# Half of a re-read block split by GpSimd for f32r matmuls

**Trace summary.** The page is one execution under the profiler, slowest core; times in us unless marked ns, Lnnn a source line. Parts: engine busy times, 40 slices in busy tenths (PEclk is TensorE's granted clock), DMA queues, the critical chain, the costliest instruction groups (busy, mean ns, idle before and its releaser), DMA issues.

```text
span 2807.8 us, 23488 instructions
## 1 busy us (share of the span) xinstructions
PE 2566.0 (91%) x8068; PEld 1498.3 (53%) x8068; DVE 2104.3 (75%) x2265; ACT 1142.8 (41%) x1262; POOL 839.0 (30%) x655
## 2 busy tenths in 40 slices
PE   0467989999999999996899999999999999999988
PEld 0123434444445655554577776776767677444444
DVE  5888877666534867558999999999999999333356
ACT  0000000000002655447787888787887877000000
POOL 0000000000000000000555455455455544677770
PEclk9779899999999999999899999999999999999999
DMA  9999988776636455541244344444444444999984
GB/s 366 394 387 414 397 342 331 287 319 279 279 149 230 150 178 182 206 169 68 90 161 163 141 173 150 165 157 142 160 157 164 150 160 175 388 390 389 387 313 133
DMA packets 116981, 662.40 MB, mean 236 GB/s; under 512 B 14208, under 2 KB 31104, under 8 KB 41344
## 3 DMA queue, kind: packets, MB, share of 16 engines
q1 hardware_dynamic: 95776, 627.28, 58.7%
q0 software_dynamic: 10496, 25.18, 2.7%
q10 hardware_dynamic: 10592, 8.46, 0.9%
HBM read 652.48 MB, written 8.39 MB: 235 GB/s over the span
## 4 chain that ended last, share of the span: by engine, by line
PE 46%; issue 35%; POOL 8%; DVE 7%; ACT 3%; DMA 0%; DVEq 0%; POOLq 0%; ACTq 0%
PE pp L826 9%; PE pp L885 9%; POOL rows L608 8%; PE gb L812 7%; PE gb L814 7%; PE gb L813 7%; DVE cand L1084 3%; DVE cand_at L1096 2%; PE pp L880 2%; PE pp L881 2%; PE pp L879 2%; ACT y L671 1%; ACT gb L663 1%; ACT aggT L671 1%; PE gb L770 0%
## 5 line engine op out<-in xcount | busy, mean ns | idle before, releaser
L964 DVE TENSOR_TENSOR acc<-acc,ring 128x2048 f32<-128x2048 f32 x202 | 463.0, 2292 | 153.9 <-DMA ring<-adjb 152.0
L1084 DVE MAX8 cand<-y 128x8 f32<-128x2048 f32 x224 | 511.2, 2282 | 84.7 <-ACT y L671 84.0
L671 ACT ACTIVATE y<-gb 128x1024 f32<-128x1024 f32 x448 | 458.6, 1024 | 277.7 <-PE gb L814 244.7
L663 ACT ACTIVATE gb<-sqb 128x1024 f32<-128x1024 f32 x512 | 526.8, 1029 | 16.5 <-PE gb L841 0.3
L812 PE MATMUL gb<-zTh 128*128 128x512 f32 x1024 | 497.1, 485 | 36.4 <-ACT gb L663 36.4
L1096 DVE FIND_INDEX8 cand_at<-cand,y 128x8 uint32<-128x2048 f32 x224 | 511.7, 2284 | 0.3 <-issue 0.3
L885 PE MATMUL pp<-ring,ycur 128*128 128x512 f32 x912 | 430.6, 593 | 0.9 <-issue 0.9
L814 PE MATMUL gb<-zTh,zTl 128*128 128x512 f32 x1024 | 406.4, 397 | 0.0
L813 PE MATMUL gb<-zTl,zTh 128*128 128x512 f32 x1024 | 404.5, 395 | 0.0
L770 PE MATMUL gb<-ring,y 128*128 128x512 f32 x704 | 330.6, 625 | 51.5 <-ACT d_all L628 27.4
L569 POOL TENSOR_TENSOR ring_low<-ring,ahigh 128x1024 fp32r<-128x1024 f32 x144 | 344.8, 2395 | 11.6
(11 more groups left out here) (116 smaller groups left out, 2019.1 us busy)
## 6 DMA issues: line engine op xcount, KB each, us to landing
ring<-adjb SPq DMA_DIRECT2D x494, 1024.0 KB, 6.3
a_tail<-adjb SPq DMA_DIRECT2D x70, 1024.0 KB, 12.5
aggT<-adjb SPq DMA_DIRECT2D x26, 1024.0 KB, 12.6
xw_g<-xT POOLq DMA_DIRECT2D x8, 512.0 KB, 4.1
ycur<-x SPq DMA_DIRECT2D x8, 512.0 KB, 6.2
yw_table<-xw_g POOLq DMA_DIRECT2D x8, 512.0 KB, 4.1
rows<-yw_table,nb_all POOLq DMA_INDIRECT x256
out<-y_out ACTq DMA_DIRECT2D x7, 512.0 KB, 4.5
```

The costliest lines, as they stand in the source:

```text
L663: act.activation(gb[:, 2 * h:2 * h + 2, :].rearrange("p a b -> p (a b)"), sqb[:, cols], ACT.Copy).then_inc(seeded, 1)
L671: act.activation(keys_of(e)[:, h * HW:(h + 1) * HW], gb[:, 2 * h:2 * h + 2, :].rearrange("p a b -> p (a b)"), ACT.Copy).then_inc(half_read ...
L964: dve.tensor_tensor(acc[:], slots1[before] if k == 1 else acc[:], slots1[slot], ALU.add).then_inc(rows_added, 1)
L1084: dve.max(best, keys_of(e)).then_inc(knn_step, 1)
```

**Timings so far.**

| what | value |
|---|---|
| median time | 2802.2 us |
| the profiled execution's own time | 2809.63 us |
| its span | 2807.8 us |
| PE busy in the span | 2566.0 us (91%) |
| DVE busy | 2104.3 us (75%) |
| ACT busy | 1142.8 us (41%) |
| POOL busy | 839.0 us (30%) |
| L826 matmuls of `pass2` | 624 records (two for each f32 matmul), starts from 835.0 to 1262.4 us |
| block load of 1 MB in that stretch, issue to landing | 4.8 us median |

**Computes.**

```python
def _lap_mul(A, x):
    d = 1.0 / jnp.sqrt(jnp.sum(A, axis=-1))
    return d[:, None] * (A @ (d[:, None] * x))

z = leaky_relu(_lap_mul(A, x) @ W1 + b1, 0.1)              # first product
d2 = max(sq[:, None] + sq[None, :] - 2.0 * (z @ z.T), 0)   # sq = row sums of z * z
S = exp(-sqrt(d2 + 1e-10) / 2)
S = where(S is among the 4 largest of its row, S, 0)
out = _lap_mul(S + A, x) @ W2 + b2                         # second product
return layernorm(x + out)
```

**Patch.** For 53 of the 78 blocks (`pass2` positions 13 to 51 and 53 to 66: positions inside a range of slots with scans, or odd ones, but not those of block rows 0 and 1) the last two column groups, `jt` 2 and 3, are multiplied by three f32r matmuls each in place of one f32 matmul each. GpSimd makes the parts: a high copy and the remainder of two 128-column tiles of `y1`, and of the second half of the block, 1024 columns. The parts of `y` and the high part of the block have two places that take turns, the low part goes to `ring_low`. GpSimd begins the parts of one such block when the block two before it in the list has been consumed.

```diff
+    scanned = [m for m in range(len(pass2)) if any(first <= m <= last for first, last in scan_slots)]
+    halved = [m for m in range(1, len(pass2)) if (m in scanned or m % 2) and pass2[m][1] > 1]
...
+        last_rows = slice(BLK, 3 * BLK)
+        ahigh2 = (zTh[:, last_rows], zTl[:, last_rows])
+        parts2 = s2("parts2", [P, 2, 2, 2, D], F32R)
...
+            def half_parts(c):
+                m = halved[c]
+                _, _, jb = pass2[m]
+                late = ring2[:, m % R2, HW:]
+                rows = y1[:, (jb * TPB + 2) * D:(jb + 1) * TPB * D].rearrange("p (t f) -> p t f", f=D)
+                y_high, y_low = parts2[:, c % 2, 0], parts2[:, c % 2, 1]
+                if c >= 2:
+                    was, _, was_jb = pass2[halved[c - 2]]
+                    if was_jb == NB - 1:
+                        pool.wait_ge(p2_rows, was + 1)
+                    else:
+                        pool.wait_ge(p2_blocks, halved[c - 2] + 1 - was)
+                pool.tensor_copy(y_high, rows).then_inc(p2_yparts, 1)
+                pool.wait_ge(p2_yparts, 2 * c + 1)
+                pool.tensor_tensor(y_low, rows, y_high.bitcast(F32), ALU.subtract).then_inc(p2_yparts, 1)
+                pool.wait_ge(loaded[m % R2], 16 * (uses1(m % R2) + m // R2 + 1))
+                pool.tensor_copy(ahigh2[c % 2], late).then_inc(p2_high, 1)
+                pool.wait_ge(p2_high, c + 1)
+                pool.tensor_tensor(ring_low[:, m % R2, HW:], late, ahigh2[c % 2].bitcast(F32),
+                                   ALU.subtract).then_inc(p2_low, 1)
+
+            pool.wait_ge(p1_rows, NB)
+            pool.wait_ge(rows_added, NB * (NB - 1))
+            pool.wait_ge(y1_ready, NB)
+            for c in range(len(halved)):
+                half_parts(c)
...
+                    bank = pp[:, 0, i % 2, :]
                     for jt in range(TPB):
-                        mm = pe.matmul(pp[:, 0, i % 2, :], y1[:, (jb * TPB + jt) * D:(jb * TPB + jt + 1) * D],
-                                       ring2[:, m % R2, jt * BLK:(jt + 1) * BLK],
-                                       start=(first and jt == 0), stop=(jb == NB - 1 and jt == TPB - 1))
+                        last = jb == NB - 1 and jt == TPB - 1
+                        cols = slice(jt * BLK, (jt + 1) * BLK)
+                        if m in halved and jt >= 2:
+                            c = halved.index(m)
+                            if jt == 2:
+                                pe.wait_ge(p2_yparts, 2 * (c + 1))
+                                pe.wait_ge(p2_low, c + 1)
+                            yh, yl = parts2[:, c % 2, 0, jt - 2, :], parts2[:, c % 2, 1, jt - 2, :]
+                            ah = ahigh2[c % 2][:, (jt - 2) * BLK:(jt - 1) * BLK]
+                            pe.matmul(bank, yh, ah, start=False, stop=False)
+                            pe.matmul(bank, yl, ah, start=False, stop=False)
+                            mm = pe.matmul(bank, yh, ring_low[:, m % R2, cols], start=False, stop=last)
+                        else:
+                            mm = pe.matmul(bank, y1[:, (jb * TPB + jt) * D:(jb * TPB + jt + 1) * D],
+                                           ring2[:, m % R2, cols], start=(first and jt == 0), stop=last)
                     mm.then_inc(p2_rows if jb == NB - 1 else p2_blocks, 1)
```

More of the change, by code:

```diff
@@ L271, in gnn_resnorm @@
         yparts = sem("yparts")
+        p2_yparts = sem("p2_yparts")
+        p2_high = sem("p2_high")
+        p2_low = sem("p2_low")
         ahigh_ready = sem("ahigh_ready")
```

**Estimate beforehand.** The prediction took TensorE to bound the second pass, with a fixed program behind it: 2802.2 us before, less 18.8 saved over 53 blocks, plus 2 of waits for GpSimd, gives 2785 us, range 2779 to 2797.

**Effect.** Faster: a run takes 0.56% less time than it did.

The changed kernel takes 2786.49 us (median of 20 runs, 2781.52 to 2801.20) against 2804.11 us before (20 runs). The ratio on record is 0.9944, with a 95% interval of 0.9935 to 0.9953: 15.7 us less, between 13.2 and 18.2. The profiled execution took 2787.49 us, with a span of 2785.7 against 2807.8.

A forecast was written before the change was run, and what follows sets the result against it.

The forecast's parts named there:

- TensorE sets the pace of the second pass: Second pass: TensorE busy throughout at full granted clock, other engines with room, so TensorE time saved brings its end forward.
- the sum: Whole kernel: 2802.2 us, less 18.8 saved on TensorE, plus 2 of waits, gives 2785.
- The saving per block: Second pass, TensorE: two f32 matmuls (1.71 us) become six f32r (1.36), gaining 0.35 us; 18.8 us over 53 blocks.
- GpSimd keeps up, with about 2 us of waits near the end: Second pass: GpSimd's splits take 4.3 to 4.6 us a block; TensorE waits about 2 us in all towards the end.
- The rival: Second pass: splits take 6.5 us, TensorE waits at each of 53 blocks, time about 2835 us; chance of slower 0.11.
- VectorE stays just below its limit: Second pass: VectorE, busy 70 of 85 us in the densest stretch, stays just below its limit; no loss put on it.
- What follows starts earlier by the same amount: Behind the second pass: a fixed program that starts earlier by the TensorE time saved, with no further gain or loss.

**Why the prediction came out.**

The forecast was 2785 us; the kernel took 2786.49, 15.7 us less than before. The main cause is the one forecast: TensorE sets the pace of the second pass (the re-read blocks, multiplied while `z` and the first scans are made), and in each of 53 blocks six f32r matmuls in place of two f32 ones shorten it. The pass went from 427.0 to 414.4 us. With the f32r matmuls on 27 blocks only it got 8.2 us shorter, with them but without GpSimd's splits 15.7, and with the splits but without them 0.9 longer. That the total came out within 2 us of the forecast is partly luck: two steps missed in opposite directions. By the sum the pass should have given 16.8 us and what follows nothing; the pass gave 12.6 and the rest of the kernel about 3.

- **The saving per block** was put at 0.35 us, 18.8 us in all. It is 0.33 (3.43 us for a block before, 3.10 after) and 17.5: the f32r matmuls start 0.23 us apart, where the sum's 1.36 us for six of them has 0.227.
- **GpSimd keeps up, with about 2 us of waits near the end**: it needs 4.57 us a block where 4.3 to 4.6 was forecast, and TensorE waited 0.7 us for the parts. The rival, splits half again as long (6.5 us a block), didn't come about. Its price of 2835 us was also added up wrongly: the 35 us from 310 to 345 were put on the time before, although the 310 already have the saving in them; about 2818 follows from those terms.
- **VectorE stays just below its limit** was the step that failed inside the pass: it put GpSimd's effect on VectorE at nothing. The busy share was no guide. TensorE's transposes wait for one operation on `z_c`, and that operation went from 0.69 to as much as 2.33 us while GpSimd was at work. The transposes' waits grew by 2.7 us, and behind the longest the clock fell to 1.2 GHz, which cost 1.6 us more. Of 17.5 us the pass kept 12.6. With GpSimd's splits left out, the operation at that place took 0.69 us, the clock held, and the pass was 3.1 us shorter still.
- **What follows starts earlier by the same amount** failed too. Behind the pass TensorE waits on ScalarE, and its clock may fall to 1.2 GHz just as the first block products of the second product come. In the profiled execution before the change they ran at the lower clock for their first 4.2 us, VectorE was 2.8 us idle for the late scores, and 7 to 8 us were lost over the next 15 scans. After it the clock had risen when they came, and the 7 to 8 us were not lost. That isn't a merit of the f32r matmuls: with them but without GpSimd's splits the profiled execution still lost these microseconds, its block products 2.2 us at the lower clock. And it needs neither them nor the splits: the kernel before, with nothing but one spare matmul that delayed the pass's end by 0.86 us, got 4.2 us faster (1.1 to 7.0); with spare matmuls that kept TensorE busy through those waits it got 5.6 us faster (2.5 to 8.7), the clock at 1.00. With that same filling in both kernels the change is worth 10.4 us by the medians and 9.3 by the ratios.

So of the measured 15.7 us, the pass accounts for 12.6 by the traces. The remainder, about 3 us (5 by the difference of the medians, 17.6), lies outside the pass. All that can be said of it is that it goes with the clock behind the pass and that a shift of the pass's end by 0.86 us is enough to bring such a gain. The profiled pair shows 9 us there, since its execution of before was 5.5 us above its median. How often single executions lose the 7 to 8 us was not counted: each kernel left one trace.

**What to carry to other kernels.**

Where TensorE sets the pace, swapping f32 matmuls for f32r triples on data that an idle engine splits pays by the distance between starts (here 0.33 us for a half block). But look at who else waits for short VectorE operations with two SBUF inputs before giving GpSimd a steady load beside them: here that took back 3.1 us of 15.7. A gain of half a per cent in a kernel whose clock falls in waits should be read from the stage's own first and last start; a control that only shifts the stage by a microsecond (here 4.2 us faster) tells how much of the total can be the clock's doing. Spare matmuls in a wait ahead of critical ones can pay by themselves (here 5.6 us).

**What the runs showed of the hardware.**

- VectorE's operation with both inputs in SBUF (the leaky ReLU on `z_c`, 128x512) takes 0.69 us alone. In 18 cases of two kernels (the whole change, and GpSimd's splits without the f32r matmuls) GpSimd's subtraction had begun first. In 13 of them the operation took 0.96 to 2.33 us and ended 0.55 us behind the subtraction, however early it had started; in the other five it began 0.12 us before the subtraction ended and took its 0.69 us. So it waits for the end of the GpSimd operation and doesn't share with it. The Trainium skill, page "SBUF — State Buffer", section "SBUF: two separate sides", says that GpSimd and a VectorE operation with two SBUF inputs share a port pair as an exclusive lock, held for the whole instruction; the trace agrees, with 0.69 us against 2.33.
- VectorE's other operations in the pass weren't held up: the 45 searches over 2048 scores, with one large input, kept their 2.29 us though GpSimd ran beside 38 of them, and so did the operations with one input in PSUM (0.34 us). In the other direction GpSimd's cast of 256 columns went from 0.40 to 0.86 us beside the operation on `z_c` and the one behind it.
- Between 800 and 1420 us of the eight traces TensorE's granted clock fell from 2.4 to 1.2 GHz behind waits of 1.8 to 7.6 us, but not behind all such waits: with every second block changed it stayed at 1.00 through a wait of 3.39 us and the products behind it. The kernel before and the one delayed by 0.86 us both fell at 1346.5 us of their spans, behind waits of 2.36 and 2.44 us; in the first the block products began 4.2 us before the clock rose, in the second 0.1 us, and the second was 4.2 us faster over its 12 runs.
